# Weight loads interleaved with the stores of the h rows, and one pure tile less, in a routed FFN kernel

### What does this kernel compute?

```python
h = x @ W.T + ((x @ A[idx].T) @ Bm[idx].T) * scalings[idx]
logits = h @ gate_w.T
rw = softmax(logits); _, sel = top_k(sigmoid(logits), 4)
w = rw[sel] / rw[sel].sum()
cw_large[token, sel] += w          # (tokens, 32)
cw_small[token, sel // 2] += w     # (tokens, 16)
moe(h, Wg, Wu, Wd, cw) = sum_e (silu(h @ Wg[e]) * (h @ Wu[e]) * cw[:, e]) @ Wd[e]
out = x + moe(h, Wg, Wu, Wd, cw_large) + 0.05 * moe(h, cWg, cWu, cWd, cw_small)
```

### What does the change do?

SyncE now issues parts 0 and 1 ahead of the store of group 0, and two more ahead of each further store, where it had issued four parts ahead of the first one. An expert's rest is counted from 1 to 128 rows where it was 0 to 127, so that there are at most 63 pure tiles, and the program has 79 tiles. The count of full tiles is computed from the count less 1.

```diff
-    PURE = TOKENS * TOP_K // P
+    PURE = TOKENS * TOP_K // P - 1
...
             sp.dma_start(w_small_up[:, :, :, :], small_up).then_inc(small_up_loaded, 16)
-            for n in range(WEIGHT_PARTS // 2):
-                load_weights(n)
             for g in range(GROUPS):
+                for n in range(g * WEIGHT_PARTS // GROUPS, (g + 1) * WEIGHT_PARTS // GROUPS):
+                    load_weights(n)
                 store_h(g)
-                for n in range(WEIGHT_PARTS // 2 + 2 * g, min(WEIGHT_PARTS // 2 + 2 * g + 2, WEIGHT_PARTS)):
-                    load_weights(n)
...
             for j in range(UNROLL):
-                sp.wait_ge(scattered[j], 16 * (TILES // UNROLL))
+                sp.wait_ge(scattered[j], 16 * len(range(j, TILES, UNROLL)))
...
-            chain(dve.tensor_tensor(counts_int[:, 0, :], counts, expert_sign[:, :], ALU.mult))
-            dve.tensor_scalar(counts_int[:, 1, :], counts_int[:, 0, :], 7, None, ALU.arith_shift_right)
-            chain(dve.tensor_scalar(counts_int[:, 2, :], counts_int[:, 0, :], P - 1, None, ALU.bitwise_and))
-            chain(dve.tensor_copy(full_rest[:, :, :], counts_int[:, 1:3, :]))
+            chain(dve.tensor_tensor(rest, counts, expert_sign[:, :], ALU.mult))
+            chain(dve.tensor_scalar(counts_int[:, 0, :], rest, -1.0, 0.0, ALU.add, ALU.max))
+            chain(dve.tensor_scalar(counts_int[:, 1, :], counts_int[:, 0, :], 7, None, ALU.arith_shift_right))
+            chain(dve.tensor_copy(full, counts_int[:, 1, :]))
+            chain(dve.scalar_tensor_tensor(rest, full, float(-P), rest, ALU.mult, ALU.add))
```

More of the change, by code:

```diff
@@ L77, in moe_kernel @@
     PLACE_STEPS = 5
-    assert KEY_STEP * (EXPERTS + 2) < 1 << 24 and EXPERTS == 2 * CHUNKS and TILES <= P and CINTER == P and TILES * P <= SLOT_STEP
+    assert KEY_STEP * (EXPERTS + 2) < 1 << 24 and EXPERTS == 2 * CHUNKS and TILES <= P and CINTER == P and (TILES + 1) % UNROLL == 0 and TILES * P <= SLOT_STEP
     h_dram = nc.dram_tensor("h_rows", [TOKENS + UNROLL * P, ROW], F32).ap()
@@ L148, in moe_kernel @@
             iota_half = sb_late("iota_half", [P, P], F16)
-            iota_tile = sb_late("iota_tile", [P, TILES, TOP_K], F16)
+            iota_tile = sb_late("iota_tile", [P, TILES + 1, TOP_K], F16)
             probs = sb_late("probs", [P, UNROLL, EXPERTS])
@@ L155, in moe_kernel @@
             row_base = sb_late("row_base", [P, BLOCKS])
-            empty_value = sb_late("empty_value", [P, TILES])
+            empty_value = sb_late("empty_value", [P, TILES + 1])
             zeros = sb_late("zeros", [P, P], F16)
@@ L166, in moe_kernel @@
             chunk_slot_end = sb_late("chunk_slot_end", [P, CHUNKS])
-            counts_int = sb_late("counts_int", [P, 3, EXPERTS], I32)
+            counts_int = sb_late("counts_int", [P, 2, EXPERTS], I32)
             full_rest = sb_late("full_rest", [P, 2, EXPERTS])
@@ L393, in _ @@
             iota(iota_half[:, :], [[1, P]], 0, 0).then_inc(iotas_made, 1)
-            iota(iota_tile[:, :, :], [[1, TILES], [0, TOP_K]], 0, 0).then_inc(iotas_made, 1)
+            iota(iota_tile[:, :, :], [[1, TILES + 1], [0, TOP_K]], 0, 0).then_inc(iotas_made, 1)
             iota(token_value[:, :], [[P, BLOCKS]], 1, 1).then_inc(iotas_made, 1)
@@ L399, in _ @@
             iota(part_left[:, :], [[1, 1]], P, -1).then_inc(iotas_made, 1)
-            iota(empty_value[:, :], [[0, TILES // UNROLL], [P, UNROLL]], TOKENS + 1, 1).then_inc(iotas_made, 1)
+            iota(empty_value[:, :], [[0, (TILES + 1) // UNROLL], [P, UNROLL]], TOKENS + 1, 1).then_inc(iotas_made, 1)
             pool.memset(zeros[:, :], 0.0).then_inc(constants_made, 1)
@@ L846, in make_tile_hot @@
                 dve.tensor_tensor(tile_hot[:, b % RING, :, :],
-                                  iota_tile[:, :, :],
+                                  iota_tile[:, 0:TILES, :],
                                   slot_tile[:, b, :].unsqueeze(1).broadcast_to([P, TILES, TOP_K]), ALU.is_equal)\
@@ L880, in _ @@
             table = bank[0][:, 0:TILES]
-            chain(dve.scalar_tensor_tensor(empty[:, :], table, 0.0, empty_value[:, :], ALU.is_equal, ALU.mult))
+            chain(dve.scalar_tensor_tensor(empty[:, :], table, 0.0, empty_value[:, 0:TILES], ALU.is_equal, ALU.mult))
             dve.scalar_tensor_tensor(gather_table[:, :], table, -1.0, empty[:, :], ALU.add, ALU.add)\
```

### Where does the old version spend its time?

The page is one execution under the profiler, slowest core; times in us unless marked ns, Lnnn a source line. Parts: engine busy times, 40 slices in busy tenths (PEclk is TensorE's granted clock), DMA queues, the critical chain, the costliest instruction groups (busy, mean ns, idle before and its releaser), DMA issues.

```text
span 351.9 us, 6755 instructions
## 1 busy us (share of the span) xinstructions
PE 299.5 (85%) x1789; PEld 250.5 (71%) x1789; DVE 211.7 (60%) x699; ACT 142.6 (41%) x419; POOL 219.4 (62%) x301
## 2 busy tenths in 40 slices
PE   4999484988999999999999999999999999991000
PEld 2455343364788888899999999999999999990000
DVE  1158459994776766555655556555565555650795
ACT  0437166672334323344444444544444444441000
POOL 4006957947588887667777776777677777752000
PEclk9999878789999999999999999999999999997555
DMA  6999999523124242453333333333333333323998
GB/s 230 438 348 311 321 266 321 160 76 93 46 75 139 73 145 75 137 163 111 111 118 106 116 116 103 119 114 108 102 102 121 116 102 121 114 68 94 386 414 343
DMA packets 19219, 58.28 MB, mean 166 GB/s; under 512 B 4592, under 2 KB 7408, under 8 KB 19056
## 3 DMA queue, kind: packets, MB, share of 16 engines
q1 hardware_dynamic: 10784, 33.95, 28.4%
q0 software_dynamic: 7680, 23.60, 21.5%
q10 hardware_dynamic: 720, 0.30, 0.3%
HBM read 41.98 MB, written 15.86 MB: 164 GB/s over the span
## 4 chain that ended last, share of the span: by engine, by line
PE 74%; DMA 11%; DVE 9%; SPq 2%; issue 1%; ACT 1%; POOL 0%; POOLq 0%; DVEq 0%; ACTq 0%
PE bank L1105 16%; PE bank L1121 12%; PE bank L1156 8%; PE bank L1158 8%; PE bank L1114 5%; PE bank L1081 5%; DMA y_back<-y_rows 4%; DMA h_rows<-h_sb 4%; PE bank L1152 4%; PE bank L980 4%; PE bank L1136 3%; PE bank L1138 2%; PE bank L968 2%; PE bank L1153 2%; SPq L359 2%; PE bank L988 1%
## 5 line engine op out<-in xcount | busy, mean ns | idle before, releaser
L422 POOL DMA_INDIRECT y_rows<-y_sb,scatter_index x80 | 82.1, 1027 | 37.2 <-issue 21.3
L415 POOL DMA_INDIRECT h_tile<-h_rows,gather_table x80 | 78.3, 978 | 31.2 <-issue 17.7
L567 ACT ACTIVATE tileT_high<-tileT 128x256 fp32r<-128x256 f32 x80 | 33.3, 416 | 98.6 <-DVE tileT L900 98.6
L1105 PE MATMUL bank<-w_high,tileT_high 128*128 (+1 forms) x160 | 71.4, 446 | 0.0
L1121 PE MATMUL bank<-w_large_up,tileT 128*128 x256 | 62.6, 326 | 0.0
L410 POOL TENSOR_SCALAR row_hot<-iota_half,slot_row,token_value 128x128 f16<-128x128 f16 x48 | 38.2, 812 | 31.0 <-DVE slot_row L765 31.0
L892 DVE TENSOR_TENSOR tileT_low<-tileT,tileT_high 128x256 fp32r<-128x256 f32 x80 | 34.0, 426 | 38.7 <-ACT tileT_high L567 38.7
L932 DVE COPY hiddenT<-bank 96x128 f32<-96x128 f32 (+1 forms) x80 | 25.2, 314 | 51.4 <-PE bank L1138 51.4
L1121 PEld LDWEIGHTS bank<-w_large_up,tileT 128*128 128x128 f32 x256 | 43.4, 190 | 3.5
L1105 PE MATMUL bank<-w_low,tileT_high 128*128 (+1 forms) x160 | 45.4, 284 | 0.0
L596 ACT ACTIVATE y_sb<-bank,h_tile 128x256 f32<-128x256 f32 x64 | 30.6, 479 | 25.9 <-PE bank L1158 25.9
(11 more groups left out here) (172 smaller groups left out, 518.9 us busy)
## 6 DMA issues: line engine op xcount, KB each, us to landing
y_back<-y_rows SPq DMA_DIRECT2D x16, 512.0 KB, 10.6
w_large_up<-large_up SPq DMA_DIRECT2D x8, 768.0 KB, 17.8
w_small_up<-small_up SPq DMA_DIRECT2D x1, 4096.0 KB, 15.2
w_large_down<-large_down SPq DMA_DIRECT2D x8, 384.0 KB, 18.1
h_rows<-h_sb SPq DMA_DIRECT2D x4, 640.0 KB, 14.2
xT<-x_blocks SPq DMA_DIRECT2D x4, 512.0 KB, 6.9
w_small_down<-small_down SPq DMA_DIRECT2D x8, 256.0 KB, 18.6
x_back<-x_rows SPq DMA_DIRECT2D x4, 512.0 KB, 3.9
```

The costliest lines, as they stand in the source:

```text
L415: pool.indirect_dma_start(h_tile[:, t % H_RING, :], None, h_dram[:, :], bass.IndirectOffsetOnAxis(gather_table[:, t:t + 1].bitcast(U32), 0))\
L422: pool.indirect_dma_start(y_dram[:, :], bass.IndirectOffsetOnAxis(scatter_index[:, j:j + 1].bitcast(U32), 0), y_sb[:, j, :], None).then_in ...
L567: nc.scalar.activation(tileT_high[:, t % 2, :, :], tileT[:, t % 2, :, :], ACT.Copy)\
L1105: last = pe.matmul(out, rows[:, j, part, :], rhs(w, part), start=t < MIXED and c == 0 and n == 0, stop=c == KC - 1 and n == len(small) - 1 ...
```

### How fast was the old version?

| | before |
|---|---|
| median of 3 executions | 352.88 us (352.14 to 354.71) |
| profiled execution, its own time | 353.87 us |
| its span | 351.9 us |
| mean granted clock of TensorE | 0.933 |
| busy PE / DVE / POOL / ACT | 299.5 / 211.7 / 219.4 / 142.6 us |
| one part of the weights (up, down, small down) | 768 + 384 + 256 KB |
| store of one group to `h_rows` | 640 KB, median 14.2 us from issue to landing |

### What did the forecast say?

It took the first stage as bound by waits through group 0's store, the last by TensorE at 2.66 us per pure tile. Sum: 352.9 - 6 (first stage) - 2.7 (tile) + 0.2 (count) = 344.4 us, range 342.2 to 347.8 us.

### Did it help?

The edit saved 2.4% of the run time.

| | before | after |
|---|---|---|
| median | 353.47 us (352.14 to 354.71) | 344.74 us (344.65 to 345.43) |
| profiled execution, its own time / its span | 353.87 / 351.9 us | 345.43 / 343.5 us |
| mean granted clock of TensorE | 0.933 | 0.943 |
| busy PE / DVE / POOL / ACT | 299.5 / 211.7 / 219.4 / 142.6 us | 294.2 / 211.1 / 218.6 / 141.2 us |

The ratio after to before is 0.976, with a 95% interval of 0.973 to 0.979. The changed kernel is 8.7 us faster. Of all executions told of in this document one was slow, 356.62 us in the kernel with no weights ahead of the first store, and comparisons with that kernel use its other nine.

A forecast was written before the change was run, and what follows sets the result against it.

The forecast's parts named there:

- The wait of 6.3 us: First stage: the store of group 0 lands near 35.5 us, so ScalarE's 6.3 us wait before copying group 2 goes.
- About 1 us back from slow products: First stage, TensorE: the next group's eight products took 4.72 us behind the pause, 3.44 us earlier; about 1 us returns.
- Some 7 us in routing: First stage: routing, table and first gather come about 7 us earlier, though not all of it reaches the tiles.
- A cap of 6 us: Start of tiles: last weights land about 70.5 us, ScalarE is free about 79.3 us, so the first stage gains 6 us.
- Only the first store was named: First stage: the chain of waits was said to run through the store of group 0, landing 14.45 us after issue.
- One tile of 2.7 us: Last stage, paced by TensorE: one pure tile fewer saves 2.7 us.
- 0.2 us for the count: VectorE: the longer count adds about 0.2 us.
- The way to slower: Group 2's rows no earlier, last two parts landing near 89 us, tiles 12 us later: about 362 us; slower given 0.02.

### Why was the prediction right in its sum, and where its steps were off?

**Main cause.** The kernel is faster because the stores of groups 0 and 1 from `h_sb` had stood in the DMA queue behind weights that nobody needed yet, and ScalarE could not copy a later group into the same buffer until they had landed. In the kernel before ScalarE's copy of group 2 waited until 44.5 us; with two parts of weights fewer ahead of the store it started at 39.60 us. With the new order of the loads alone the kernel took 346.77 us against 353.59 us, 6.8 of the 8.7 us. The tile left out with the new count alone gave 2.1 us (351.53 us).

**The wait of 6.3 us goes: right in kind, one microsecond too large.** The first store was expected to land near 35.5 us; it landed 4.7 us behind its issue at 30.36 us, at 35.1 us, and nothing waited for it. But the 6.32 us were ScalarE's idle time, and that began before its own input was there. Counted from the store's issue, the copies began 44.54 - 30.01 = 14.53 us later before and 39.60 - 30.36 = 9.24 us later after: 5.3 us. An idle time names what ended it last; what stood ready just before that (here TensorE's rows, with 1.04 us of idle time still there after) has to be taken off. TensorE's own wait of 5.53 us was the better row.

**About 1 us back from slow products: right, a little low.** After the pause the eight products took 4.93 us, and without it 3.60 us. The records show why: in the windows of the two stretches the granted clock was 0.73 of full speed before (45.8 to 50.9 us, right behind the pause) and 1.00 after (40.5 to 44.3 us, no pause ahead). The two levels are 1.2 and 2.4 GHz, so before the stretch was run in part at the lower. The clock had been 1.00 from 30 to 39.5 us, 0.70 from 39.5 to 45 us, when TensorE stood, and was 1.00 again from 50.9 us on. The Trainium skill says in "TensorE: Matmul & The Clock Gate", Part 1, that the clock is halved by default and that activity releases it; this trace agrees, with the 0.73 behind an idle TensorE.

**Some 7 us in routing: 5.8 us in the profiled pair, 6.85 us with the order alone.** The wait and the clock account for 6.6 us (5.3 + 1.3). Between the changed kernel and the one with the order alone the first gather differs by 1.0 us: 0.5 us of it is that the changed kernel's first store was issued later (30.36 against 29.86 us), before any wait for a store, and the other 0.5 us lies mostly behind the last `top_key`, where the new count is.

**A cap of 6 us, since the last weights would land 2.2 us later and hold ScalarE: wrong.** The prediction put their landing at 70.5 us and ScalarE free at 79.3 us. They landed at 66.2 us, 2.1 us earlier than before, and ScalarE was free at 75.0 us, 3.2 us ahead of the first tile. The mechanism exists, as the kernel with no weights ahead of the first store showed (landing 77.8 us, ScalarE at the first tile 8.3 us later than in the changed kernel, 351.98 us in all; a late store of group 3 held up the first tile's rows by 6.7 us there too), but it wasn't at work here. Two steps failed. The first is the 640 KB of the store of group 2, which the prediction added in front of the last weights, for 2.2 us. They were no addition: the DMA had moved 21.0 MB when the last weights landed in the kernel before and 21.1 MB in the changed one, and in the kernel before only 0.02 MB followed in the next 3.7 us. That store was issued behind all the weights and still was nearly all moved by the time they had landed.

The second is the rate, taken as unchanged at about 290 GB/s: the 21 MB took 68.3 us at 308 GB/s before and 66.2 us at 318 GB/s after. In the window 45 to 60 us it was 286 GB/s before and 321 GB/s after, 319 GB/s with the order alone, 317 GB/s with only the first store moved, and 295 GB/s with the old order and 79 tiles, so it goes with the order of the loads. Why isn't settled, and the landing also differs between traces of one order: with the old order and 79 tiles the last weights were there by 67.0 us.

**Only the first store was named: incomplete.** The change moves the store of group 1 as well. With just the first one moved up, the kernel took 349.85 us: the copies of group 3 then stood for 6.55 us behind the second store, and 3.1 us of the gain were gone. The prediction counted 6 us from a chain of waits that showed one store; the second stood ready behind it, unseen, because the first had delayed everyone who would have run into it. In the kernel before it was issued at 40.11 us and landed 16.5 us later, at 56.6 us, and the copies of group 3 began at 56.7 us without a pause in front of them.

**One tile of 2.7 us, and 0.2 us for the count: right for the tile, the count a little low.** The stretch from first gather to last scatter fell by 2.70 us, and by 2.61 us with the tile alone. The stretch from the last `top_key` to the end of `gather_table` holds the longer count. It grew by 0.2 us with the old order of the loads (17.6 to 17.8 us) and by 0.6 us with the new one (17.5 us with the order alone, 18.2 us in the changed kernel), each from one trace of a kernel.

**The way to slower** was that the rows of group 2 would not come earlier and the last weights would be issued near 56 us. Their store was issued at 49.26 us, 6.3 us earlier than before, and the last parts right behind it. The price did not follow from its own terms either: a landing near 89 us and the 8.8 us that ScalarE needs behind it make 97.8 us, 13.6 us later than the 84.2 us at which ScalarE took the first tile before, for about 364 us, where 12 us and 362 us were counted.

The sum, 344.4 us against 344.74 us measured, is closer than its terms, and that is luck in part: the wait was 1 us too large, the clock 0.3 us too small, and the cap took off about 1 us that was not lost, so that two errors of 1 us cancelled. It also started from 352.88 us, where the median with one more execution is 353.47 us.

### What carries over to other kernels?

In a queue that serves bulk loads and small stores that free a buffer, count for each store what stands ahead of it and when the buffer's next writer wants it, and do so for all stores of the ring: freeing the first alone brought 3.7 of 6.8 us. Bulk ahead of a store can be too much or too little. Of four, two and no parts ahead of the first store two was best here: four made the buffer late (353.59 us against 346.77), none left the queue empty and the weights late (351.98 us against 344.74). A fair guess is as much as the queue gets through before the store is issued; one and three parts were not tried. Before adding a store's bytes to what stands ahead of a load, check whether they aren't moved ahead of its landing already. A wait's worth is read where its input would else have been ready, not from the start of the idle time.

### What did the runs show that was not expected?

A long pause of TensorE went with an uncertain time. The kernels in which it stood for over 5 us at once between 30 and 90 us spread over some 2 to 4 us: 352.17 to 354.84 us (before, pause 5.53 us, 19 executions), 350.03 to 353.05 us (one tile less alone, 5.89 us, 10), 348.85 to 350.79 us (only the first store moved up, 8.34 us, 4), 351.09 to 354.98 us (no weights ahead of the first store, 5.65 us and just ahead of the first tile, 9). The two without such a pause, at most 2.9 us, spread over 0.8 and 0.4 us, in 4 executions each (344.65 to 345.43 us for the changed kernel and 346.63 to 347.05 us for the order alone). The eight products behind the pause for the first store took 4.93 us in one trace and 5.71 us in another, at granted clocks of 0.73 and 0.63 in windows around them, and 3.60 us with no pause. That the clock's return makes the whole spread was not tested.
